# Four bf16 matmuls of a constant per expert, and the sums of exponentials in eight pieces over six steps

**Profiler page.** How to read it: one execution, slowest core, us unless ns; L and a number is a source line. 1 busy time by engine, 2 the same in 40 slices (tenths; PEclk the granted TensorE clock), 3 DMA queues, 4 the chain that set the end, 5 groups by cost and what they waited for, 6 DMA issues and landing times. The chain is left out here.

```text
span 9100.4 us, 229634 instructions
## 1 busy us (share of the span) xinstructions
PE 7663.7 (84%) x63679; PEld 6903.2 (76%) x63679; DVE 7032.3 (77%) x20413; ACT 5163.7 (57%) x14482; POOL 6251.2 (69%) x9104
## 2 busy tenths in 40 slices
PE   7999999989999999899839688888888888668676
PEld 6888888888888888888827577777777777457444
DVE  7999999989989999899842688888888888723222
ACT  4666666678888888888800145545545545401222
POOL 5777777768878887788830578878878878522444
PEclk9999999999999999999955899999999999856666
DMA  2222222223333333333324456656656656333999
GB/s 83 74 74 74 72 71 73 74 69 107 105 103 105 107 103 103 103 103 103 92 62 122 122 148 170 163 146 169 164 144 169 166 140 159 81 101 92 395 401 384
DMA packets 1036609, 1204.82 MB, mean 132 GB/s; under 512 B 127056, under 2 KB 850640, under 8 KB 1002832
## 3 DMA queue, kind: packets, MB, share of 16 engines
q1 hardware_dynamic: 678864, 771.03, 29.6%
q10 hardware_dynamic: 307840, 274.24, 10.4%
q0 software_dynamic: 49152, 151.18, 4.3%
HBM read 777.92 MB, written 417.11 MB: 131 GB/s over the span
## 5 line engine op out<-in xcount | busy, mean ns | idle before, releaser
L1753 PE MATMUL ps_conv<-cv_parts,cv_band 128*128 128x127 f16 (+1 forms) x12288 | 1626.7, 232 | 243.1 <-DMA cv_band<-bands 99.1
L1753 PEld LDWEIGHTS ps_conv<-cv_parts,cv_band 128*128 128x128 bf16 x12288 | 1342.0, 149 | 405.3 <-issue 235.5
L1753 PE MATMUL ps_conv<-cv_signs,cv_band 128*128 128x127 f16 (+1 forms) x12288 | 1619.3, 231 | 0.0
L1753 PEld LDWEIGHTS ps_conv<-cv_signs,cv_band 128*128 128x128 f16 x12288 | 1316.2, 149 | 0.0
L2002 POOL TENSOR_TENSOR cv_norm<-cv_x,cv_mean 128x512 f32<-128x512 f32 x512 | 807.5, 1577 | 419.2 <-DVE cv_parts L1941 352.4
L1887 DVE SCALAR_TENSOR_TENSOR cv_x<-ps_conv,unscale,cv_x 128x128 f32<-128x128 f32 x2048 | 797.6, 457 | 333.0 <-PE ps_conv L1753 319.7
L848 PE MATMUL ps_queries<-ctx,qa_qt 128*128 (+1 forms) x4096 | 831.2, 348 | 194.7 <-ACT qa_qt L903 108.1
L848 PEld LDWEIGHTS ps_queries<-ctx,qa_qt 128*128 128x128 f32 x4096 | 679.0, 195 | 298.6 <-issue 137.4
L889 ACT ACTIVATE qa_qp<-qa_qb,qa_bias,qa_sc 128x128 f32<-128x128 f32 x2048 | 842.0, 491 | 1.3 <-POOL qa_bias L983 1.3
L248 PE MATMUL ps_keys<-wk,ka_x 128*128 128x192 f32 x4096 | 842.0, 329 | 0.0
L309 ACT ACTIVATE ka_kp<-ka_kb,ka_bias,ka_sc 128x128 f32<-128x128 f32 x2048 | 841.5, 485 | 0.0
(11 more groups left out here) (303 smaller groups left out, 20739.1 us busy)
## 6 DMA issues: line engine op xcount, KB each, us to landing
cv_band<-bands SPq DMA_DIRECT2D x4096, 38.2 KB, 2.0
x_wide<-qa_x SPq DMA_DIRECT2D x512, 260.0 KB, 3.9
cv_x<-x_wide ACTq DMA_DIRECT2D x256, 520.0 KB, 4.3
ka_x<-in_x SPq DMA_DIRECT2D x128, 1024.0 KB, 4.8
qa_x<-in_x SPq DMA_DIRECT2D x128, 1024.0 KB, 7.1
x_rows<-cv_x ACTq DMA_DIRECT2D x256, 512.0 KB, 4.1
tc_x<-x_rows SPq DMA_DIRECT2D x512, 256.0 KB, 9.0
out<-tc_o POOLq DMA_DIRECT2D x512, 256.0 KB, 6.1
```

The source lines that it names most:

```text
L1753: last = nc.tensor.matmul(out[:, to], weights.bitcast(BF16) if kind == 0 else weights, moving, start=dy == 1 and step == 0, stop=dy == 2 a ...
```

**Old kernel.**

| | us |
|---|---|
| time, median of 3 runs (9101.49 to 9118.79) | 9106.06 |
| profiled execution, its own time | 9102.06 |
| its span in the profile | 9100.4 |
| TensorE (PE) busy | 7663.7 (84%) |
| VectorE (DVE) busy | 7032.3 (77%) |
| ScalarE (ACT) busy | 5163.7 (57%) |
| GpSimd (POOL) busy | 6251.2 (69%) |
| mean granted TensorE clock, of full | 0.904 |

**Reference program.**

```python
def _L0_ffn_ref(x, gate_w, gate_b, weight1, weight2):
    logits = jnp.einsum('bsd,ed->bse', x, gate_w) + gate_b
    probs = jax.nn.softmax(logits, axis=1)          # over the tokens: max and sum of exponentials
    vals, idx = jax.lax.top_k(probs.transpose(0, 2, 1), K)      # K = 8
    ...
    pooled = jnp.einsum('bked,bke->bed', gathered, topv)
    ones = jnp.ones((E, Bn, 1), dtype=x.dtype)
    h = jnp.concatenate([pooled.transpose(1, 0, 2), ones], axis=-1)
    h = jax.nn.gelu(jnp.einsum('ebd,edh->ebh', h, weight1), approximate=False)   # 16 x 128 by 128 x 512
    h = jnp.concatenate([h, ones], axis=-1)
    out = jnp.einsum('ebh,eho->ebo', h, weight2)                                 # 16 x 512 by 512 x 128
    ...
# layer 0
x = x + _L0_conv_ref(_ln_c(x), ...)      # keys, then queries
t = _to_tokens(x)
t = t + _L0_ffn_ref(_ln_t(t), ...)       # experts, layer 0
# layer 1
x = x + _L1_conv_ref(_ln_c(x), ...)      # convolution
t = t + _L1_ffn_ref(_ln_t(t), ...)       # experts, layer 1
```

**Change tried.** In the experts' loop each expert's first product is preceded by four bf16 matmuls (128 x 128 weights, 448 columns, all ones) into columns 64 to 511 of its PSUM bank, which nobody reads; the first product then writes columns 0 to 63 of that bank. In the queries' stage the sums of exponentials of an image are taken in eight pieces of 1024 logits instead of two of 4096, at steps 10 to 15 (one, one, one, one, two and two pieces); the totals are copied once per image, and one reduction adds the eight of each image afterwards.

```diff
+STEADY = 4
...
+PIECES = 8
...
-        self.total = sb(tag + "_total", [128, 2])
+        self.total = sb(tag + "_total", [128, 2, PIECES])
...
-def gate_sums(nc, act, g, k, b, par, part):
+def gate_sums(nc, act, g, k, b, par, pieces):
 
     act.wait_ge(g.best, b * BEST_RISES + BEST_RISES)
-    L = g.logits[:, 2 * par + part, :]
-    nc.scalar.activation(L, L, ACT.Exp, bias=g.negmax[:, par:par + 1],
-                         accum_out=g.total[:, part:part + 1]).then_inc(g.sums, 1)
-    act.wait_ge(g.sums, b * 2 + (part + 1))
-    nc.scalar.copy(k.totals[:, part, bass.ds(b, 1)], g.total[:, part:part + 1])
+    size = 8192 // PIECES
+    for n in pieces:
+        L = g.logits[:, 2 * par + n * size // 4096, n * size % 4096:n * size % 4096 + size]
+        nc.scalar.activation(L, L, ACT.Exp, bias=g.negmax[:, par:par + 1],
+                             accum_out=g.total[:, par, n:n + 1]).then_inc(g.sums, 1)
+    if pieces[-1] == PIECES - 1:
+        act.wait_ge(g.sums, b * PIECES + PIECES)
+        nc.scalar.copy(k.totals[:, bass.ds(b, 1), :].rearrange("p a n -> p (a n)"), g.total[:, par, :])
...
                 slots(act, steps, body, inner=image_loops(nb, act, {}, {
-                    11: lambda b, par: gate_sums(nc, act, g, k, b, par, 0),
-                    14: lambda b, par: gate_sums(nc, act, g, k, b, par, 1)}))
+                    10 + n: lambda b, par, pieces=pieces: gate_sums(nc, act, g, k, b, par, pieces)
+                    for n, pieces in enumerate(((0,), (1,), (2,), (3,), (4, 5), (6, 7)))}))
...
-                    nc.vector.tensor_tensor(k.total[:, :], k.totals[:, 0, :], k.totals[:, 1, :], ALU.add)
+                    nc.vector.tensor_reduce(k.total[:, :], k.totals[:, :, :], AX.X, ALU.add)
...
+            steady = sbi("steady", [128, 448], BF16)
+            steady_in = sem(tag + "steady_in")
...
                     def body(i, r, first):
                         pe.wait_ge(w_in[r], 32 * (i + 1))
                         until(pe, biased, i, r + 1 - R)
+                        if first and r == 0:
+                            pe.wait_ge(steady_in, 1)
+                        for _ in range(STEADY):
+                            nc.tensor.matmul(ps[:, r, 64:512], steady[:, 0:128], steady[:, :], start=True, stop=True)
...
                 @block.vector
                 def _(dve):
+                    nc.vector.memset(steady[:, :], 1.0).then_inc(steady_in, 1)
...
-    k.totals = sb("totals", [128, 2, nb])
+    k.totals = sb("totals", [128, nb, PIECES])
```

**Outcome.** Change in run time: -1.6%.

| | before | after |
|---|---|---|
| time, median us (range, runs) | 9108.15 (9101.49 to 9118.79, 4) | 8964.34 (8953.01 to 8974.16, 4) |
| ratio, 95% interval | | 0.9841 [0.9824, 0.9858] |
| span of the profiled execution, us | 9100.4 | 8964.7 |
| mean granted TensorE clock | 0.904 | 0.924 |

What follows compares the result with a forecast made beforehand. The prediction took TensorE at clock 0.50 to bound the experts' loops, and TensorE's waits on ScalarE's copy to cost the queries 92.3 us. It summed 9106 - 120 - 45 = 8941 us, predicted 8940 us, range 8870 to 9060.

Steps and rivals of the forecast that it cites:

- TensorE bounds the loop at half clock: Experts' loops: TensorE is always busy at clock 0.50, 3.64 us per expert, 466 us for 128 experts in two layers.
- the constant lies wholly on its path: Experts' loops: the added matmuls all count as TensorE time, 0.88 us per expert at clock 1.00, twice that at half.
- long streams lift the clock: Experts' loops: the added 448-column matmuls raise the granted clock from 0.50, so an expert costs 2.70 us.
- The experts' term: Experts' loops: each expert costs 2.70 us, 0.94 us less; 128 of them give back 120 us.
- The queries' term: Queries' stage: sums in eight pieces replace TensorE's long stops by small waits; 45 us saved, between 0 and 92 us.
- mostly the clock: Queries' stage: the 45 us gain is chiefly the clock no longer falling behind stops, plus slack that is used.
- Under 2 us: Queries' stage: many small TensorE waits, each below 2 us, replace the stops behind ScalarE's sums of 3.71 us.
- The feared other side: Experts' loops: clock stays at 0.50, each expert costs 3.64 + 1.76 us, 225 us added, time 9286 us; slower 0.15.

**Why the prediction was right: the clock of the experts' loop doubled.**

The main cause of the 144 us is the granted clock of TensorE in the two experts' loops. It was 0.50 (1.2 GHz) from the first expert to the last and is 1.00, but for the first 10 to 15 us of each loop, since the constant is streamed in front of each first product. With the constant alone the kernel took 8999.96 us against 9105.6 us, 106 us less by these medians and 97 us (82 to 112) by the ratio of the runs; the loops' stretches were 60.3 and 55.4 us shorter. With the constant cut to 16 columns the clock stayed at 0.50, and the kernel took 9090.23 us, against 9070.54 us without any constant.

Point by point:

- That TensorE bounds the loop at half clock, and that the constant lies wholly on its path, was right: TensorE is 100% busy in the steady part of the loop before and after, and an expert went from 3.64 to 2.64 us although 0.77 us of new work was put into it. The forecast had 2.70 us. It priced the constant by the convolution's 127-column matmuls at 0.88 us; the timeline shows 0.77 us. The products took 0.89 + 0.98 = 1.87 us, where half of 3.64 us had been taken.
- The Trainium skill, page "TensorE: Matmul & The Clock Gate", section "Wait — 56ns, not 53.3ns?", gives N / 2.4 GHz + 2.5 ns between matmuls at full clock. For 448 columns that makes 0.189 us and 0.76 us for four, an estimate; the trace agrees with its 0.77 us.
- That long streams lift the clock was argued without a row that showed it, and the runs bear it out: four matmuls of 448 columns per expert lifted it in each of the eight loops that had them at their start, 9 to 19 us after the first, and four of 16 columns never did. The same page of the Trainium skill, section "What's actually happening", says "the default state is throttled, and activity releases the throttle". That the constant lifted the clock agrees with the sentence. If activity is read as the profile's busy share, the traces differ from it: in the loop before, that share was 100% for over 200 us, at 0.50.
- The experts' term was 120 us. The stretches in the traces show 60.9 + 56.6 = 117.5 us. The difference to 128 us (128 experts, 1.00 us each) is mainly the first experts of each loop, which pay for the constant while the clock is still at 0.50.
- The queries' term was 45 us, an estimate with bounds 0 and 92. Measured: 38.0 us in the stage, and 35 us (22 to 48) with the pieces alone. The term was set between wide bounds and not added up, so that it came near is partly luck. Its reason, "mostly the clock", is borne out by four traces with the pieces over six steps (without the constant, with 16 columns of it, with it in the first four experts only, and with two matmuls of it): TensorE's busy time in the stage is 2370.0 to 2371.9 us, against 2397.3 us before, for the same number of instructions at a mean clock of 0.98 to 0.99 instead of 0.97, and its idle time 192 to 195 us, against 206.7 us. So 25 to 27 us came from the busy time and 12 to 15 us from waits. The changed kernel's own trace has it half and half, with 2379.4 us busy and 186.6 us idle, 18 and 20 us less. In all five the waits for ScalarE's copy fell from 107.1 us to 87.3 to 87.8 us; in the four, waits for VectorE's rows (`qa_x`) grew from 82.6 us to 91.7 to 94.8 us and took part of that back. "Under 2 us" for the new waits was also low, as the longest is 2.4 us, behind a step with two pieces, where the clock still falls to 0.72.
- What matters in the queries is the spread, not the split. With four pieces at step 11 and four at step 14 the stage took 2657.4 us, against 2566.3 us spread over six steps and 2604.3 us before.
- A term that the forecast did not have: the convolution was 16.5 us longer in the changed kernel's trace, the largest of the terms by which the time came out 24 us above the 8940 us of the forecast. In the eight traces, one of each kernel, its stretch is 2699.6 to 2708.1 us (mean 2704.7) in the four whose loops stay at 1.00 once the clock has risen, and 2691.6 to 2704.8 us (mean 2697.4) in the four others, among them the kernel before with the shortest. The ranges overlap, so more than half of the 16.5 us is probably scatter between executions; whether the 7 us between the means are real, and why, stays open. It may be part of why the constant alone gave 97 us (106 by the medians) and not the 116 us that its two loops gained.
- The feared other side, that the clock stays at 0.50 despite the constant, did not come; only the version with 16 columns stayed there.

**What to carry to other kernels.**

Read the granted clock of each stage beside its busy share: the loop at 100% busy and 0.50 was bound by TensorE at its lower clock, and 0.77 us of useless long streams per 3.64 us of small fp32 products brought each expert down to 2.64 us; two streams instead of four brought it to 2.26 us, so the least amount that still lifts the clock is worth a search. Here it had to go on for as long as the stage did, as with the constant in the first four experts only the clock fell back to 0.50, and the weights must still arrive at the new pace (a DMA share of 0.83 was still free of waits, while without the constant they came late at 1.98 us per expert). Work that an engine slips between two steps of a pipeline should be cut to the slack of one step and spread: the same eight pieces gained 35 us in six steps, and in two they made the stage 53.1 us longer than before.

**What the runs showed of the hardware.**

- TensorE kept a clock of 0.50 for over 200 us of unbroken work in small fp32 matmuls, half of whose instructions move 16 columns and half 128.
- Once lifted, the clock stayed at 1.00 for about 20 us under those same products without the constant (about 11 us in layer 1), and then fell to 0.50. Whether they hold it for a while or it only falls late, no run here separates.
- With four matmuls of 448 columns per expert the clock rose 9 to 19 us after the first of them (eight loops in four traces), with two about 21 us after it (two loops in one trace).
- Four matmuls of 16 columns with 128 x 128 bf16 weights cost 0.13 us at half clock.
